# ScalarE makes both whole halves of the turned input in a ten-phase attention kernel

### What does this kernel compute?

```python
def block(x, context):
    h = layernorm(x, ln1_g, ln1_b)
    x = attention(h, h, wq1, wk1, wv1, wo1, bo1) + x          # "self": 16 heads of 64
    h = layernorm(x, ln2_g, ln2_b)
    x = attention(h, context, wq2, wk2, wv2, wo2, bo2) + x    # "cross": 77 keys of 192 channels
    h = layernorm(x, ln3_g, ln3_b)
    a, gate = split(h @ w_up + b_up)
    return (a * gelu(gate)) @ w_down + b_down + x             # "ff": 1024 wide

x = block0(x, ctx)
x = block1(x, ctx)
x = layernorm(masked_attention(x, ctx, mask) + x, gamma, beta)   # "masked": 8 heads of 256
x = block3(x, ctx)
```

### What does the change do?

ScalarE now writes both whole halves of h back into the banks (VectorE wrote the first), with a wait on its own high half; VectorE is left with the second high half and the two low halves. xhat is written in halves of 128 channels by both engines, and TensorE waits for each. GpSimd waits for the statistics directly, without the extra semaphore increment of `hold`. The identity products ahead of phases 8 and 9 go from 17 to 14. The last fold unit of a cross phase is done half before the turn and half behind it. Fold copies of unit 2 and 3 are moved up between and behind ScalarE's passes, except ahead of the masked phase. `norms(g)` counts the normalised phases up to g.

```diff
-IDLE_PRODUCTS = {8: 17, 9: 17}
+IDLE_PRODUCTS = {8: 14, 9: 14}
...
         for k in range(KT):
             for j in range(JT):
-                if k == 0:
-                    if masked:
+                if masked:
+                    if k == 0:
                         pe.wait_ge(x_done, JT * (g - 1) + j + 1)
-                    else:
-                        pe.wait_ge((xhat_ready, xhat_by_act)[j], norms(g))
+                else:
+                    pe.wait_ge((xhat_ready, xhat_by_act)[j], KT * (norms(g) - 1) + k + 1)
...
         if g in FOLD_AFTER:
             for u in range(1, ahead):
                 fold_unit(pe, g, u)
+            if PHASES[g][0] == "cross":
+
+                fold_unit(pe, g, MPAIRS - 1, (0,))
         if g + 1 < len(PHASES):
             pe_turn_x(pe, g + 1)
         if g in FOLD_AFTER:
+            if PHASES[g][0] == "cross":
+                fold_unit(pe, g, MPAIRS - 1, (1,))
+                return
             for u in range(ahead, MPAIRS):
                 fold_unit(pe, g, u)
...
     def act_xhat(act, g):
-        nc.scalar.activation(xhat[:, 1, :], xhat[:, 1, :], ACT.Copy, scale=rstd[:, 1:2]).then_inc(xhat_by_act, 1)
+        for k in range(KT):
+            half = xhat[:, 1, k * P:(k + 1) * P]
+            nc.scalar.activation(half, half, ACT.Copy, scale=rstd[:, 1:2]).then_inc(xhat_by_act, 1)
...
     def act_hT_high(act, g, between=lambda: None):
         between()
+        act.wait_ge(hTh_by_act, n)
+        nc.scalar.activation(turnbank(g)[0][:, 0:SEQ], turnbank(g)[0][:, 0:SEQ], ACT.Identity, scale=gain, bias=offset)\
+            .then_inc(hT32_by_act, 1)
         act.wait_ge(hTh_by_dve, n)
...
             act_xhat(act, g + 1)
-            act_hT_high(act, g + 1)
-        if folds:
+
+            early = folds and g + 1 != MASKED_PHASE
+            act_hT_high(act, g + 1, (lambda: fold_copy(2)) if early else (lambda: None))
+            if early:
+                fold_copy(3)
+        if folds and g + 1 == MASKED_PHASE:
             fold_copy(2)
             fold_copy(3)
...
         dve.wait_ge(rstd_ready, g + 1)
-        nc.vector.tensor_scalar(xhat[:, 0, :], X[:, 0, :], mv[:, 0, 0:1], rstd[:, 0:1],
-                                ALU.subtract, ALU.mult).then_inc(xhat_ready, 1)
+        for k in range(KT):
+            half = slice(k * P, (k + 1) * P)
+            nc.vector.tensor_scalar(xhat[:, 0, half], X[:, 0, half], mv[:, 0, 0:1], rstd[:, 0:1],
+                                    ALU.subtract, ALU.mult).then_inc(xhat_ready, 1)
...
         nc.vector.tensor_scalar(hTh[:, 1, :], second, *gain_of(g, 1), ALU.mult, ALU.add).then_inc(hTh_by_dve, 1)
-        dve.wait_ge(hTh_by_act, n)
-        nc.vector.tensor_scalar(first, first, *gain_of(g, 0), ALU.mult, ALU.add).then_inc(hT32_by_dve, 1)
-        hold(dve, hT32_by_dve, n)
-        minus(hTl[:, 0, :], first, hTh[:, 0, :]).then_inc(hT_ready, 1)
-        dve.wait_ge(hT32_by_act, n)
-        minus(hTl[:, 1, :], second, hTh[:, 1, :]).then_inc(hT_ready, 1)
+        for k, whole_ in enumerate((first, second)):
+            dve.wait_ge(hT32_by_act, KT * (n - 1) + k + 1)
+            minus(hTl[:, k, :], whole_, hTh[:, k, :]).then_inc(hT_ready, 1)
...
     def pool_rsqrt(pool, g):
-        hold(pool, ln_stats, JT * (g + 1))
+        pool.wait_ge(ln_stats, JT * (g + 1))
```

More of the change, by code:

```diff
@@ L203, in build @@
     xhat_ready, xT_ready, hT_ready = sem("xhat_ready"), sem("xT_ready"), sem("hT_ready")
-    hTh_by_act, hTh_by_dve, hT32_by_act, hT32_by_dve = (
-        sem("hTh_by_act"), sem("hTh_by_dve"), sem("hT32_by_act"), sem("hT32_by_dve"))
+    hTh_by_act, hTh_by_dve, hT32_by_act = (
+        sem("hTh_by_act"), sem("hTh_by_dve"), sem("hT32_by_act"))
     fold_ready, fold_done = sem("fold_ready"), sem("fold_done")
@@ L1426, in pool_bias @@
         n = norms(g) - 1
-        hold(pool, xhat_ready, n + 1)
+        hold(pool, xhat_ready, KT * (n + 1))
         hold(pool, bias_loaded[n % 2], 16 * (n // 2 + 1))
@@ L1434, in pool_stream @@
         if PHASES[g][0] != "masked":
-            hold(pool, xhat_ready, norms(g))
+            hold(pool, xhat_ready, KT * norms(g))
         for n, i in enumerate(chunks):
```

### What did one profiled run look like?

One profiled execution on the slowest core, in us unless ns is written; L12 is line 12 of the kernel. 1 busy time (PEld: TensorE's weight loads), 2 busy tenths in 40 slices (PEclk: granted clock), 3 DMA queues, 4 the chain that ended last, 5 costly groups with the idle time before them and its releaser, 6 DMA issues.

```text
span 381.8 us, 7676 instructions; the slowest of 8 cores (362.6 to 381.8 us)
## 1 busy us (share of the span) xinstructions
PE 369.4 (97%) x2712; PEld 319.1 (84%) x2712; DVE 240.6 (63%) x558; ACT 201.8 (53%) x689; POOL 189.7 (50%) x128
## 2 busy tenths in 40 slices
PE   7999999999999999999999999999899999899996
PEld 6888887898899987888789789879778887787896
DVE  5888785375543347888648645325669996576553
ACT  5765653665343335656477444452546774484342
POOL 1259970897199299923087349960146461200200
PEclk9888888888888888889999999999999999999999
DMA  7659991268359259531146175582001000000000
GB/s 202 212 107 213 301 266 44 78 167 235 116 117 280 87 145 254 169 110 57 43 166 187 46 205 129 181 209 68 0 2 58 0 3 2 14 3 0 3 2 27
DMA packets 14664, 43.02 MB, mean 113 GB/s; under 512 B 2178, under 2 KB 4194, under 8 KB 14626
## 3 DMA queue, kind: packets, MB, share of 16 engines
q1 hardware_dynamic: 13328, 41.46, 38.9%
q10 hardware_dynamic: 1298, 1.07, 1.2%
HBM read 42.26 MB, written 0.26 MB: 111 GB/s over the span
## 4 chain that ended last, share of the span: by engine, by line
PE 87%; DVE 6%; issue 3%; ACT 2%; DMA 1%; POOL 1%; DVEq 0%; POOLq 0%
PE O_ps L349 9%; PE T L488 6%; PE A L296 5%; PE A L303 4%; PE A L297 4%; PE Q L303 4%; PE Q L296 4%; PE S L620 4%; PE Q L297 4%; PE S L473 4%; PE T L682 3%; PE M L327 2%; PE A L820 2%; PE M L473 2%; PE T L296 1%
## 5 line engine op out<-in xcount | busy, mean ns | idle before, releaser
L1448 POOL TENSOR_TENSOR W<-stage,W 128x1024 fp32r<-128x1024 f32 x51 | 121.1, 2375 | 19.6 <-ACT W L862 10.7
L1446 POOL CAST W<-stage 128x1024 fp32r<-128x1024 f32 x49 | 50.9, 1040 | 39.2 <-PE A L303 23.9
L1423 POOL TENSOR_TENSOR rstd<-mv,halves 128x2 f32<-128x2 f32 x10 | 7.6, 760 | 106.1 <-DVE mv L1152 106.1
L1049 ACT ACTIVATE S<-S,negmax 128x77 f32<-128x77 f32 x104 | 31.2, 304 | 13.6 <-DVE negmax L1302 11.4
L296 PE MATMUL Q<-hTh,W 128*128 128x256 f32 x124 | 36.1, 319 | 0.9 <-ACT hTh L883 0.5
L297 PE MATMUL Q<-hTh,W 128*128 128x256 f32 x124 | 32.9, 293 | 0.0
L943 ACT ACTIVATE S<-S,negmax 128x256 f32<-128x256 f32 x66 | 29.7, 453 | 5.9 <-DVE negmax L1225 5.8
L862 ACT ACTIVATE oTh<-O_ps 128x256 fp32r<-128x256 f32 (+1 forms) x36 | 15.9, 441 | 28.5 <-PE O_ps L349 27.2
L488 PE MATMUL T<-ident,prob 128*128 128x128 f32 x192 | 29.7, 298 | 0.4 <-DVE prob L1241 0.3
L349 PE MATMUL O_ps<-probT,V 128*64 128x256 f32 x192 | 29.5, 423 | 0.1
L862 ACT ACTIVATE probT<-T 128x512 f32<-128x512 f32 x24 | 14.3, 598 | 27.8 <-PE T L488 27.8
(11 more groups left out here) (275 smaller groups left out, 1050.8 us busy)
## 6 DMA issues: line engine op xcount, KB each, us to landing
stage<-w_in SPq DMA_DIRECT2D x53, 512.0 KB, 5.4
W<-w_in SPq DMA_DIRECT2D x20, 384.0 KB, 6.7
W<-w_in SPq DMA_DIRECT2D x8, 512.0 KB, 6.6
bias<-bias_in ACTq DMA_DIRECT2D x7, 128.0 KB, 3.2
stage<-w_in SPq DMA_DIRECT2D x2, 256.0 KB, 5.2
bias<-bias_in SPq DMA_DIRECT2D x2, 128.0 KB, 5.1
mln<-mln_in SPq DMA_DIRECT2D x2, 128.0 KB, 7.6
out<-X SPq DMA_DIRECT2D x2, 128.0 KB, 2.3
```

What stands on the lines that cost most here:

```text
L1049: e = nc.scalar.activation(scores, scores, ACT.Exp, bias=negmax[:, u, i:i + 1], accum_out=sums[:, u, i:i + 1])
L1446: nc.gpsimd.tensor_copy(high(i), staged(i)).then_inc(pool_high, 1)
L1448: nc.gpsimd.tensor_tensor(low(i), staged(i), high(i).bitcast(F32), ALU.subtract).then_inc(pool_split, 1)
```

### How fast was the old version?

| | before |
|---|---|
| median of 3 runs | 383.84 us (383.34 to 386.34) |
| the profiled execution's own time | 383.62 us |
| its span, slowest core (core 6) | 381.8 us |
| spans of cores 0, 1, 6, 7 | 381.8, 381.6, 381.8, 381.6 us, granted clock 0.92 |
| spans of cores 2, 3, 4, 5 | 365.5, 362.7, 364.6, 362.6 us, granted clock 1.0 |
| TensorE busy | 369.4 us, 97% of the span |
| VectorE, ScalarE, GpSimd busy | 240.6, 201.8, 189.7 us |
| TensorE in the chain that ended last | 87% |

### What happened to the run time?

Run time went down by 5.2%.

The changed kernel takes 363.68 us (median of 4 runs, 362.28 to 364.63), the kernel before 383.63 us in the same comparison; the ratio is 0.9476, with a 95% interval of 0.9447 to 0.9504. The forecast of 381.0 us (378.8 to 384.0) missed it by 17 us.

A forecast was written before the change was run, and what follows sets the result against it. TensorE, busy for 97% of the span, was taken as the bound, with gains only at phase ends. Savings of 2 x 0.45 + 2 x 0.7 + 0.6 + 0.2 - 0.3 = 2.8 us gave 381.0 us, range 378.8 to 384.0 us.

The forecast's parts named there:

- This change can earn only where TensorE has nothing useful to do: Whole kernel: TensorE is busy for 97% of the span, so gains come only at the ends of phases.
- ScalarE's weight split now stands ahead of the whole half: At the kernel's start: ScalarE splits weights before making the whole half, costing about 0.3 us.
- Into the last two phases: Ends before the last two phases: fewer identity products, earlier xhat halves and earlier low halves save 0.45 us each.
- From cross attention to feed-forward with fold units: Two such ends: half a fold unit fills TensorE's wait and unit 2's copy moves, saving 0.7 us each.
- The two ends without folds or identity products: Two phase ends lacking fold units and identity products: perhaps 0.3 us saved at each.
- The others: The remaining phase ends: 0.2 us saved in all.
- The sum of 2.8 us: Whole kernel: 2 x 0.45 + 2 x 0.7 + 0.6 + 0.2 - 0.3 us saved, so 381.0 us.
- The slower case: Nine turns: ScalarE becomes the chain, second low half 0.2 to 0.3 us later each, about 386 us; over 1% slower: 0.07.

The follow-up runs named there:

- the changed start alone: Kernel before with the changed norm (xhat halved, both whole halves by ScalarE, GpSimd's direct wait) in phase 0 only; median 366.78 us, ratio 0.9998 at full clock.
- all but the changed start: Changed kernel with the first phase's norm put back (xhat whole, first whole half by VectorE, GpSimd's wait with its increment); median 380.71 us.

### Why was the prediction wrong?

The main cause of the measured 20 us is TensorE's granted clock. In 45 of 55 executions over all comparisons the kernel before lost clock on at least one pair of cores, which the traces show as 0.81 of the 2.4 GHz level from about 13 to 175 us; this costs 17 us (median 383.7 us against 366.5 us for its own executions at full clock). The changed kernel lost it in 0 of 16. What keeps it is a pause in TensorE's first dense stretch, ahead of the first low-half products at about 9 us: 0.14 us on four cores, 0.31 us on the other four, and 0.1 us more ahead of the next products. It comes from ScalarE making the first whole half in phase 0, behind its weight split. Runs in both directions show it. With the changed start alone the clock fell in 0 of 10 executions, and on the same chip with all but the changed start in 4 of 5 (kernel before: 12 of 19). With a pause put into the kernel before by one wait of TensorE it fell in 0 of 4 against 7 of 7. With the pause taken out of the changed kernel by giving the first whole half back to VectorE it fell in 8 of 8, at 381.1 us, and with the pause filled with two passes of real data in 5 of 5, at 381.0 us; those two ran on a chip where the kernel before fell in 8 of 8 and the changed kernel did not run.

Point by point:

- "This change can earn only where TensorE has nothing useful to do." This is the step that failed. It took the speed of TensorE's own work as given, though the table of the kernel before had two clocks in it: four cores at 0.92 and 381.8 us, four at 1.0 and 362.6 to 365.5 us. The time of the slowest core was that of the clock, and the sum had no term for it. A question that page allowed was what TensorE did ahead of 13 us, and whether the change touches it. It does: the forecast itself found the edit at the start.
- "At the kernel's start ScalarE's weight split now stands ahead of the whole half, which costs about 0.3 us." The delay is there: the two low halves are ready 2.63 and 3.09 us after the first turn on core 6 of the changed kernel, 2.32 and 2.65 us on core 3 of the kernel before, and TensorE waits for them. But with the changed start alone and both kernels at full clock the ratio is 0.9998 (0.9963 to 1.0033), so it costs nothing that can be measured. What the wait does to the clock is worth 17 us with the opposite sign.
- Into the last two phases, 0.45 us each from fewer identity products, halved xhat and ScalarE's whole halves: measured 0.67 and 0.68 us. Of the last, 0.62 us come from the earlier turn (forecast 0.4) and only 0.06 us behind it, so ScalarE's whole half brought next to nothing there: the first low half was ready 2.07 instead of 2.21 us after the turn, the second 2.53 instead of 2.54.
- From cross attention to feed-forward with fold units, 0.7 us each: measured 0.74 us each.
- The two ends without folds or identity products, 0.3 us each: measured 0.19 and 0.21 us. The others, 0.2 us in all: 0.05 us into the second self phase and 0.22 us behind the masked phase.
- The sum of 2.8 us: with both at full clock 0.9909 (0.9864 to 0.9953), which on the 366.5 us of the kernel before is 3.3 us; with both at the low clock 0.9916 (0.9885 to 0.9946). So the arithmetic of the waits was good to half a us, and it was the smaller part.
- The slower case, that ScalarE becomes the chain and delivers the second low half late at each turn, did not come: at none of seven ends was the first low-half product later than before, and behind the turn the second low half was later at one end only, by 0.1 us.

The Trainium skill, on its page "TensorE: Matmul & The Clock Gate", under "Seeing it yourself", describes a peak-current limiter that takes a whole die to 13/16 of 2.4 GHz. The granted clock of 0.81 agrees with 13/16. The whole die does not: in every execution here whose clocks are on record and that lost clock, cores 0 and 1, 2 and 3, 4 and 5, 6 and 7 went by pairs, and in the profiled execution of the kernel before cores 2 and 3 kept 1.0 beside 0 and 1.

The same place of the Trainium skill says that the limiter is driven by current and so depends on the data, and that it holds while the load lasts. Whether it depends on data no run here settles: with the pause filled by an identity product the clock fell in 1 of 4, by two passes of real data in 5 of 5, but the identity product left some 0.17 us of the pause on three cores, and the two ran on different chips. That it holds does not agree: on core 6 of the kernel before the clock was back at 1.00 from 175 us, with TensorE busy for 5.00 of 5.00 us. By a rule that the clock stays down under load, the time would not have been 383 us but well above, as 19.1 us were lost in the first 175 us alone.

What stays open: why a pause this short is enough, and whether it must stand near 9 us. How long it must be, and on which cores, is open too: with two passes of real data two cores kept a pause of 0.07 and 0.1 us and fell with their neighbours, while with ScalarE making the first whole half in the start alone four cores had 0.1 us and one had none, and all kept the clock. Dropping the second identity products made a pause near 7 us and left 1 of 4, but five cores had the one near 9 us as well; no run put one behind 10 us. Nor do the runs tell why some chips let the kernel before fall in 12 of 19 and others in 8 of 8.

### What carries over to other kernels?

Read the granted clock of every core before the waits: where cores with the same program and much the same data differ by 19 us at 0.92 and 1.0, the clock is the first candidate, and the stretch just ahead of the fall is where to look. Count over many executions in how many a pair falls, for the kernel before on the same chip too; one profile of each does not separate a kernel from its luck. Where all cores start the same dense products at once, try one short wait of TensorE in the first dense stretch; here one changed wait (0 of 4 against 7 of 7) gave 17 us, five times the 3.3 us that the whole rework of the norms gave.

### What did the runs show of the hardware?

- The clock falls by pairs of cores. One pair or all four may be down in the same execution: with the pause filled with real data, cores 6 and 7 alone in one, all eight in another.
- A fall lasts about 160 us and ends under full load: 13.0 to 174.7 us on core 6 before, 15.3 to 174.6 us with the pause filled with real data. Over the 22 cores that fell in the four profiled executions with falls it begins at 11.9 to 16.4 us and ends at 173.5 to 176.0 us. In a few executions the mean clock was lower still, 0.815 to 0.857, and the time 399.8 to 407.0 us.
- The pauses that went with a kept clock were 0.14 us (the changed kernel) and 0.18 us (TensorE waiting for both low halves) on core 6, each with 0.1 us more ahead of the next row.
- The spacing of products shows the clock too. Core 6 of the kernel before at 28 us, granted 0.81, starts 256-column passes every 0.13 us:

```profile
28.26 0.30 PE L297 MATMUL A<-W,oTh 128*128 128x256 f32 x1
28.40 0.30 PE L296 MATMUL A<-W,oTh 128*128 128x256 f32 x1
28.53 0.31 PE L297 MATMUL A<-W,oTh 128*128 128x256 f32 x1
```

At full clock it is every 0.12 us.
